# Coordinates' graph product made two passes ahead, in two buffers, in a graph-network tower with an attention and expert block

## The diff under test

The y product of pass i+2 is made at step 6 of pass i, with a further wait that both parts of pass i+1 are written; ScalarE writes its high part at step 7 of pass i. yhi and ylo have two buffers, used in turn. VectorE writes the low part where it did, at step 0 of the pass before the one that uses it. ScalarE's, VectorE's and SyncE's loops hold two passes each; TensorE's holds one, and its last pass but one stands by itself. Products and transfers are as many as before.

```diff
-        yhi = sb("yhi", [XCOLS, V], F16)
-        ylo = sb("ylo", [XCOLS, V], F16)
+        yhi = sb("yhi", [XCOLS, 2, V], F16)
+        ylo = sb("ylo", [XCOLS, 2, V], F16)
...
-            def iteration(i, more_x=True):
+            def iteration(i, turn, more_x=True):
                 if more_x:
                     sp.wait_ge(y_mm, i + 2)
                     load_x(bass.ds(i * XCOLS + 2 * XCOLS, XCOLS))
                 sp.wait_ge(y_split, i + 2)
                 sp.wait_ge(l0_done, i * GROUPS + GROUPS // 2)
-                load_y(sp, 0, high + low)
+                load_y(sp, 0, 1 - turn, high + low)
                 sp.wait_ge(l0_done, i * GROUPS + GROUPS)
-                load_y(sp, 1, high + low)
-
-            with sp.Fori(0, ITERS - 2) as i:
-                iteration(i)
-            iteration(ITERS - 2, more_x=False)
+                load_y(sp, 1, 1 - turn, high + low)
+
+            with sp.Fori(0, (ITERS - 3) // 2) as j:
+                for turn in range(2):
+                    iteration(2 * j + turn, turn)
+            iteration(ITERS - 3, 0)
+            iteration(ITERS - 2, 1, more_x=False)
...
-            def body(i, first=False, last=False):          # ScalarE
+            def body(i, turn, first=False, last=False, closing=False):
...
-                    if s == 0 and not last:
+                    if first and s == 0:
+                        y_high(1, 1)
+                    if s == 7 and not (last or closing):
                         act.wait_ge(yt_in[0], 64 * (i + 1))
                         act.wait_ge(yt_in[1], 64 * (i + 1))
-                        y_high(i + 1)
+                        y_high(i + 2, turn)
...
                     if s == 0 and not last:                # VectorE
-                        y_low(i + 1)
+                        y_low(i + 1, 1 - turn)
...
-            with v.Fori(1, ITERS - 1) as i:
-                body(i)
-            body(ITERS - 1, last=True)
+            with v.Fori(0, (ITERS - 3) // 2) as j:
+                for turn in range(2):
+                    body(2 * j + 1 + turn, 1 - turn)
+            body(ITERS - 2, 1)
+            body(ITERS - 1, 0, last=True)
...
-                    if s == 0 and not last:                # TensorE
-                        y_product(i + 1)
+                    if first and s == 0:
+                        y_product(1)
+                    if s == 6 and not (last or closing):
+                        pe.wait_ge(y_split, i + 2)
+                        y_product(i + 2)
...
-            with pe.Fori(1, ITERS - 1) as i:
+            with pe.Fori(1, ITERS - 2) as i:
                 body(i)
+            body(ITERS - 2, closing=True)
             body(ITERS - 1, last=True)
```

More of the change, by code:

```diff
@@ L412, in build, with load_y @@
         per = PADDED * CIN // XLOADS
-        def load_y(eng, half, parts):
+        def load_y(eng, half, turn, parts):
             for k, part in parts:
                 eng.dma_start(yt[CIN * STACK * k:CIN * STACK * (k + 1), half * YPAD:half * YPAD + GROUP],
-                              part[half * CIN * HALF:(half + 1) * CIN * HALF, :]).then_inc(yt_in[half], 16)
+                              part[half * CIN * HALF:(half + 1) * CIN * HALF, turn, :]).then_inc(yt_in[half], 16)
         high = ((0, yhi), (1, yhi))
@@ L602, in _, with y_high @@
         def _(act):
-            def y_high(i):
+            def y_high(i, turn):
                 act.wait_ge(y_mm, i + 1)
-                act.activation(yhi[:, :], bank[6][0:XCOLS, 0:V], ACT.Copy, scale=cols["sx"][0:XCOLS, :])\
+                act.activation(yhi[:, turn, :], bank[6][0:XCOLS, 0:V], ACT.Copy, scale=cols["sx"][0:XCOLS, :])\
                    .then_inc(y_hi_done, 1)
@@ L632, in _ @@
             act.wait_ge(s_sx, 1)
-            y_high(0)
+            y_high(0, 0)
             act.wait_ge(y_hi_done, 1)
-            load_y(act, 0, high)
+            load_y(act, 0, 0, high)
             act.wait_ge(y_split, 1)
-            load_y(act, 0, low)
-            load_y(act, 1, high + low)
+            load_y(act, 0, 0, low)
+            load_y(act, 1, 0, high + low)
             act.wait_ge(s_set, 1)
@@ L659, in body @@
                         p_copy(G + 1, s + 1)
-            body(0, first=True)
-            with act.Fori(1, ITERS - 1) as i:
-                body(i)
-            body(ITERS - 1, last=True)
+            body(0, 0, first=True)
+            with act.Fori(0, (ITERS - 3) // 2) as j:
+                for turn in range(2):
+                    body(2 * j + 1 + turn, 1 - turn)
+            body(ITERS - 2, 1, closing=True)
+            body(ITERS - 1, 0, last=True)
             away = hbar[:, :].rearrange("p (i f) -> p i f", f=STEP)[:, :, AWAY[1] * FRAMES:(AWAY[1] + 1) * FRAMES]
@@ L860, in _ @@
             v.wait_ge(y_hi_done, 1)
-            v.scalar_tensor_tensor(ylo[:, :], bank[6][0:XCOLS, 0:V], c["sx"][0:XCOLS, :], yhi[:, :],
+            v.scalar_tensor_tensor(ylo[:, 0, :], bank[6][0:XCOLS, 0:V], c["sx"][0:XCOLS, :], yhi[:, 0, :],
                                    ALU.mult, ALU.subtract).then_inc(y_split, 1)
@@ L888, in _, with y_low @@
             v.sem_inc(s_set, 1)
-            def y_low(i):
+            def y_low(i, turn):
                 v.wait_ge(y_hi_done, i + 1)
-                v.scalar_tensor_tensor(ylo[:, :], bank[6][0:XCOLS, 0:V], c["sx"][0:XCOLS, :], yhi[:, :],
+                v.scalar_tensor_tensor(ylo[:, turn, :], bank[6][0:XCOLS, 0:V], c["sx"][0:XCOLS, :], yhi[:, turn, :],
                                        ALU.mult, ALU.subtract).then_inc(y_split, 1)
@@ L947, in sum_h1, with body @@
                          .then_inc(done, n)
-            def body(i, first=False, last=False):
+            def body(i, turn, first=False, last=False):
                 for s in range(GROUPS):
@@ L1261, in fold_weights, with body @@
                   .then_inc(s_mmset, 1)
-            def body(i, first=False, last=False):
+            def body(i, first=False, last=False, closing=False):
                 for s in range(GROUPS):
                     G = i * GROUPS + s
-                    if s == 0 and not last:
-                        y_product(i + 1)
+                    if first and s == 0:
[3 more added lines that the diff above has]
+                        y_product(i + 2)
                     if first and s == 2:
```

## The computation

```python
def _layer(x, A, W, b, g, be, m, v, relu):
    x = jnp.einsum('btvc,co->btvo', x, W)
    x = jnp.einsum('uv,btvo->btuo', A, x)
    x = (x + b - m) * (g * jax.lax.rsqrt(v + EPS)) + be
    return jax.nn.relu(x) if relu else x
...
x = _layer(x, A, W0, ..., relu=True)     # 3 -> 128
x = _layer(x, A, W1, ..., relu=True)     # 128 -> 128
x = _layer(x, A, W2, ..., relu=False)    # 128 -> 64
h = x.mean(axis=2)                       # over the 75 nodes
h = h + attn(_layernorm(h)); h = h + ffn(_layernorm(h))
```

## Where the time went without the edit

| | before |
|---|---|
| time, median of 3 | 2820.88 us (2820.87 to 2822.16) |
| the profiled execution: time / span | 2820.14 us / 2818.4 us |
| TensorE busy, 0 to 100 / 100 to 1200 / 1200 to 2300 us | 36.29 / 1100.00 / 1100.00 us |
| VectorE, ScalarE, GpSimd busy, 1200 to 2300 us | 1072.84, 1064.97, 883.62 us |
| granted TensorE clock, 100 to 2300 us / mean | 1.00 / 0.975 |

### One profiled run, no edit

How to read it: one execution, slowest core, us unless ns; L and a number is a source line. 1 busy time by engine, 2 the same in 40 slices (tenths; PEclk the granted TensorE clock), 3 DMA queues, 4 the chain that set the end, 5 groups by cost and what they waited for, 6 DMA issues and landing times.

```text
span 2818.4 us, 98364 instructions
## 1 busy us (share of the span) xinstructions
PE 2635.6 (94%) x29487; PEld 2145.0 (76%) x29487; DVE 2662.5 (94%) x5178; ACT 2564.7 (91%) x6134; POOL 1981.4 (70%) x2247
## 2 busy tenths in 40 slices
PE   1999999999999999999999999999999997857877
PEld 1888888888888888888888888888888886634444
DVE  8999999999999999999999999999999997669998
ACT  0999999999999999999999999999999995459998
POOL 0788788788788788788788888887887885512222
PEclk9999999999999999999999999999999997669999
DMA  6000000000000000000000000000000000000000
GB/s 145 10 10 10 10 10 9 10 10 9 10 10 10 10 10 10 10 10 10 10 10 10 10 10 10 10 10 10 10 9 10 10 9 2 0 1 7 7 7 8
DMA packets 150717, 34.59 MB, mean 12 GB/s; under 512 B 148299, under 2 KB 148811, under 8 KB 150567
## 3 DMA queue, kind: packets, MB, share of 16 engines
q1 hardware_dynamic: 149399, 33.69, 6.1%
q10 hardware_dynamic: 1296, 0.63, 0.1%
HBM read 9.87 MB, written 2.10 MB: 4 GB/s over the span
## 4 chain that ended last, share of the span: by engine, by line
PE 82%; issue 8%; DVE 4%; POOL 4%; ACT 1%; POOLq 0%; DMA 0%; SPq 0%; DVEq 0%; ACTq 0%
PE bank L1219 40%; PE bank L1235 28%; PE bank L1207 11%; POOL xs L576 2%; PE bank L1201 1%; DVE xmax L820 1%; PE bank L1303 1%; PE bank L1340 1%; PE bank L1310 0%; POOL xs L583 0%; POOL xs L585 0%; POOL xs L518 0%; POOL xs L537 0%; POOL ptlo L486 0%; DVE xs L1031 0%
## 5 line engine op out<-in xcount | busy, mean ns | idle before, releaser
L486 POOL TENSOR_TENSOR ptlo<-pt,pthi 128x375 f16<-128x375 f32 x1640 | 1459.6, 902 | 468.7 <-ACT pthi L615 468.6
L1219 PE MATMUL bank<-ablk,h0hi 125*128 125x150 f16 (+1 forms) x9840 | 1294.3, 239 | 0.9 <-DVE h0lo L898 0.9
L1219 PE MATMUL bank<-ablk,h0lo 125*128 125x150 f16 (+1 forms) x4920 | 1129.5, 239 | 0.0
L898 DVE SCALAR_TENSOR_TENSOR h0lo<-bank,h0hi 125x384 f16<-125x384 f32 x1640 | 907.1, 553 | 58.6 <-ACT h0hi L610 2.8
L615 ACT ACTIVATE pt<-bank 128x375 f32<-128x375 f32 x1640 | 801.8, 489 | 75.8 <-PE bank L1219 3.5
L610 ACT ACTIVATE h0hi<-bank 125x384 f16<-125x384 f32 x1640 | 831.9, 507 | 13.1 <-PE bank L1207 13.1
L1219 PEld LDWEIGHTS bank<-ablk,h0hi 125*128 125x128 f16 x9840 | 839.6, 98 | 4.3 <-DVE h0lo L898 1.2
L615 ACT ACTIVATE pthi<-bank 128x375 f16<-128x375 f32 x1640 | 802.7, 489 | 0.0
L935 DVE SCALAR_TENSOR_TENSOR q<-bank,col,abar 128x375 f32<-128x375 f32 x1230 | 740.0, 602 | 1.0 <-PE bank L1235 0.9
L1207 PEld LDWEIGHTS bank<-w0b,yt 72*128 72x128 f16 x4920 | 400.3, 100 | 226.6 <-DMA yt<-ylo 67.1
L946 DVE TENSOR_REDUCE hbar<-q 128x750 f32 (+1 forms) x615 | 568.9, 925 | 0.2
(11 more groups left out here) (232 smaller groups left out, 2204.2 us busy)
## 6 DMA issues: line engine op xcount, KB each, us to landing
yt<-yhi SPq DMA_DIRECT2D x816, 8.8 KB
yt<-ylo SPq DMA_DIRECT2D x816, 8.8 KB
xs<-in_x SPq DMA_DIRECT2D x20, 360.4 KB, 15.8
xcur<-xs SPq DMA_DIRECT2D x205, 35.2 KB, 2.1
out<-xs SPq DMA_DIRECT2D x16, 128.0 KB, 2.0
ew<-in_ew SPq DMA_DIRECT2D x3, 512.0 KB, 9.6
bn1row<-in_bn1t ACTq DMA_DIRECT2D x1, 320.0 KB, 3.4
bn2row<-in_bn2t ACTq DMA_DIRECT2D x1, 160.0 KB, 3.4
```

The source lines that it names most:

```text
L486: pool.tensor_tensor(ptlo[:, s % PBUF, :], pt[:, s % PBUF, :], pthi[:, s % PBUF, :], ALU.subtract)\
L898: v.scalar_tensor_tensor(h0lo[:, s % HBUF, :], bank[s % 2][0:BLOCK, 0:BLOCKS * C], 0.0, h0hi[:, s % HBUF, :], ALU.max, ALU.subtract).then_ ...
L1219: mm = pe.matmul(bank[2 + s % 2][:, c0:c0 + width], h[:, s % HBUF, b * C:(b + 1) * C], a[0:BLOCK, ABASE[b]:ABASE[b] + width], start=first, ...
```

## A guess before measuring

The prediction took TensorE to set the tower's pace, with at most 39 us to regain from earlier loads at step 5 and almost none expected; 2820.9 us and about 0 gave 2820 us, range 2810 to 2828 us.

## On the chip

New time over old: 1.0101, so slower.

The changed kernel takes 2850.56 us (median of four, 2845.88 to 2851.27) against 2820.88 us: ratio 1.0101, 95% interval 1.0084 to 1.0118, so 1% slower. The profiled execution took 2845.88 us with a span of 2844.1 us.

What follows compares the result with a forecast made beforehand.

Steps and rivals of the forecast that it cites:

- The y product costs TensorE the same at step 6 as at step 0.: On TensorE in each pass, moving the y product between these steps cancels, adding about 0 to the time.
- Nothing is added but one wait a pass that has long been met.: Over a whole pass, the change adds only one already satisfied wait, counted as about 0.
- The low part stays at VectorE's step 0, and SyncE still waits for it, so the loads start where they did.: At the first transfer, 0.12 us after the low part's end: loads come no earlier, so almost none of 39 us returns.
- Were the loads earlier, GpSimd would hold the same step.: At step 5, layer-1 weights need GpSimd's ptlo, ready near 1010.33; the 0.11 us would become waiting for ptlo.
- The way to slower that was named: High part ahead of ScalarE's step 7 copy delays ptlo; 0.05 us a pass gives 2831 us; slower by over 0.2%: 0.17.

## Looking back

### Why the prediction was wrong

The kernel became 1% slower, 2850.6 us against 2820.9 us, where no change and 2810 to 2828 us were forecast. The main cause: the change put the 0.17 us y product inside a ring of dependences that closes once a pass of the tower, and the ring had only 0.08 us to spare. It runs from the y low part on VectorE over SyncE's four transfers, layer 0 of step 5 on TensorE, ScalarE's and VectorE's splitting of it, back to VectorE's next low part. In the kernel before it needed about 11.02 us of a pass of 11.10 us. What held that pass was another wait at step 5: `w1_product` started 0.13 us after GpSimd had written ptlo, the low part that it multiplies. With the product inside, the ring takes 11.19 us, and a first transfer that starts 0.10 us later in every second pass makes it 11.25 us on average in the changed kernel. 205 times 0.15 us are 31 us, for 29.7 us measured.

- **"The y product costs TensorE the same at step 6 as at step 0."** This step failed. The cost on TensorE is the same, the place is not. At step 0 the product came too late to delay the next low part: VectorE was by then working through its queue without a wait. At step 6 it delays the graph product, ScalarE's copy of it waits 0.18 us, and VectorE's stretch from the splitting of layer 0 to the next low part grows from 5.18 to 5.31 us. With the product and its wait moved alone, and nothing else of the change, a pass took 11.19 us and the kernel was slower by 0.65% (0.48 to 0.82%), about 18 us: 0.17 us, less the 0.08 us that the ring had to spare, in each of 205 passes.
- **"Nothing is added but one wait a pass that has long been met."** This failed too. In every second pass SyncE starts the first transfer 0.10 us later behind the low part, in each kernel with the two-pass loops and both of SyncE's waits. With those loops and buffers alone the time did not move (2820.9 us, ratio 1.0006), because the ring had 0.08 us to spare; with the product in the ring it was paid for. It accounts for the rest of the loss: the periods of 11.19 us are those of the product alone, and those of 11.31 us have the delay. With one of SyncE's two waits taken out, which shortened that stretch to 0.03 us, the loss fell from 1.01 to 0.41%.
- **"The low part stays at VectorE's step 0, and SyncE still waits for it, so the loads start where they did."** The first half was right: the low part releases the loads, and the high part's move is without effect (with it put back, 2847.1 us, ratio 1.0106). The conclusion was wrong: TensorE's wait for the loads at step 5 grew from 0.33 to 0.56 us a pass. The step took the low part's time as given, but the low part stands in VectorE's queue behind work that the previous loads released. The prediction followed the chain from the low part to the loads to step 5 and did not ask what sets the next low part; rows of the one trace would have answered it.
- **"Were the loads earlier, GpSimd would hold the same step."** This was borne out, and it held already with the loads where they were. The prediction counted 0.19 us a pass at step 5, 39 us in all, as the most that earlier loads could return; about half of it, 0.09 us, was `w1_product` waiting for ptlo. With the low part moved a step earlier the wait for the loads vanished, the wait for ptlo grew to 0.20 us, `w1_product` again started 0.13 us after ptlo's end, and the time was 2818.1 us, a ratio of 0.9999 to the kernel before. So the 39 us were not there to be had. That ptlo sets the 11.10 us rests on the order of the rows and on the equal period of the two kernels; no run took its cost away.
- **The way to slower that was named**, the high part at step 7 delaying what GpSimd needs, was not the one: 2847.1 us without it.

With the product at step 4 VectorE's stretch fell to 5.02 us, but the time only to 2831.9 us, since the product then no longer filled TensorE's time before step 0, where it came to wait 0.24 us for another ptlo. With the low part at step 0, of the three places tried (steps 0, 4 and 6) the product cost least at step 0, where it was.

The Trainium skill, Perfetto Trace Analysis, section Optimization Strategy, says that "consistent bubbles" can mean that there is not enough memory for the next tile. The trace of before had one, 0.33 us at step 5 in every pass, and the second buffers, of yhi and ylo, did not remove it: with buffers and loops alone it was 0.38 us (51.6 / 135). Whether a further buffer for yt would, no run shows. The section also advises making the dependency that blocks the gap start sooner; the run with the earlier low part did that, the gap went, and the time stayed, because ptlo held the same step.

### What to carry to other kernels

In a pipelined loop, find the ring: start at an instruction that is released late, and follow releasers back until the same instruction of the pass before. The terms always add up to the period, so look at each link for what ends its wait last: a ring sets the period only where none of its links waits for something else, and otherwise it has that wait to spare. Work that is moved into a ring is free only up to this slack, here 0.08 us, even when its engine idles a little in the same pass. And look at the wait behind a gap before the gap is worth its length: here a later wait in the same step held the period with or without it.

### What the runs showed of the hardware

- SyncE's queue starts a transfer 0.11 to 0.12 us after the end of the instruction that it waits for when two waits stand ahead of it, and 0.03 us after with one. The Trainium skill, Perfetto Trace Analysis, section Identifying Dependency Chains, says that an instruction that waits for several engines may have a separate semaphore instruction put before it. The traces list no such instruction; the difference of 0.09 us is all that they show of its price here.
- In a SyncE loop of two passes one of the two was 0.10 us later at the first transfer, in all five kernels where both waits stood there (0.21 us behind the low part against 0.11 to 0.12 us), and at the second pair of transfers where one wait was left out. Why was not tried: the place in the loop's code and the buffer that is read change together.
- A pair of these transfers keeps SyncE's queue for 1.6 us (0.8 us each), so four of them are 3.2 us of the 4.6 us from the first start to the release of layer 0.
